# Edge expansion in chunk pairs: paired loads and stores, one-hot matrices compared from broadcast destinations, bucket numbers read mid-group, first edge layer in half-height matmuls

## The chip, the cores and the metric

The kernel runs on one core of one Trainium2 chip. The metric is the device time of one execution in microseconds. A core has a matrix engine (PE, with its weight loads shown apart as PEld), a vector engine (DVE), a scalar engine (ACT), GpSimd (POOL), the queue engine SyncE (SP), and 16 DMA engines that all queues share.

## What is computed

A graph network on 6250 nodes of 256 values and 200,000 edges sorted by destination, twice a graph layer and twice a feed-forward layer. The two edge sums that matter here, from the first graph layer, and the edge weights of the second:

```python
a_in = jax.ops.segment_sum(feat_in[src] * iw[:, None], dst, num_segments=N)
a_out = jax.ops.segment_sum(feat_out[dst] * ow[:, None], src, num_segments=N)
...
r = jax.nn.silu(edge_rbf @ M1)
r = jax.nn.silu(r @ M2)
r = jax.nn.silu(r @ M3)
tpw = (r @ M4).reshape(-1, 4, C)
```

`edge_rbf` is 16 values an edge, the hidden width is 64, and `tpw` has 256 values an edge.

## The kernel before

The program is a row of stages. The change is in the stage called expand (`expand_stage`, tiles named `exp_...`) and, in one place, in the message stage (`message_stage`, tiles `msg_...`). Every engine's instructions stand in an order written by hand, and engines wait for each other by semaphores.

Edges are worked on in chunks of 128, one edge in each partition. There are 1664 chunks, four to a group called a quad, so 416 quads; both chunks of a pair lie in the same bucket of 128 destination nodes, and chunks of a bucket whose edges run out are filled with edges that are sent to a dump area. Expand does two things side by side.

**Spreading.** For a quad, SP reads each chunk's offset from a table (`value_load`, L815) and loads 128 records of 8 words (L817: sources, destination, weights, place) into `rec`, which has 8 quads of buffers. DVE (`prepare`, L903 to L923, two quads ahead) subtracts the bucket's base from the destinations (L910) and compares the result with a row of counts, which gives a one-hot matrix `which` for each chunk (L916). PE transposes it (`turn_which`, L1092), ACT copies the transpose to `whichT` (`turn_out`, L989), PE multiplies it by the projected node values of the bucket (`spread_pair`, L1103; the bucket's number comes from `buckets`, L1151, a table read on PE's own queue at the start of each quad), ACT scales the product into `out_row` (L1000), which has 4 quads of buffers, and POOL sends the 128 rows of 1056 bytes of each chunk to their places in `sent_rows` (L838, a scatter with indices).

**Edge network.** `EdgeMlp` takes 1000 edges at a time (a group: 8 chunks of 125 edges in 125 partitions, 200 groups; one group goes beside two quads, so the last 16 quads have none). ACT loads the edges' rows for 32 chunks at a time (L476, 125 partitions), PE turns them (L447) and applies three layers (L453, L460) with ACT's Silu between them, then the last one (`pe_weigh`, L468), DVE scales the result into `out` (L544), which has 4 buffers, and ACT stores the whole group, 8448 bytes in each of 125 partitions, to `edge_w` (`act_store`, L491). The message stage loads `edge_w` again, chunk by chunk (L1689, L1691), beside POOL's gathers (L1705).

PE's order within a quad is: bucket numbers, transposes for the next quad, first pair of the spreading, a layer, a piece of the weighing, second pair, a layer or an input, another piece of the weighing.

Of the kernel before, what the change touches and what calls it, by code (L numbers as in the profile page):

```python
# [11 lines left out]
P = 128  # L12
# [131 lines left out]
class Sorter:  # L144
# [38 lines left out]
    def tables_on_vector(self, dve):  # L183
# [6 lines left out]
        for n in range(4):  # L190
# [5 lines left out]
            if side == "dst":  # L196
                link(nc.vector.tensor_scalar(K.base[:, here], K.ps[3][:, 0:PART], float(TILES - 1), float(P),
                                             ALU.min, ALU.mult))
                at = K.row["off"]
# [16 lines left out]
    def count_on_tensor(self, pe, tables=True):  # L216
# [20 lines left out]
        per = 3 if self.side == "dst" else 1  # L237
# [159 lines left out]
class EdgeMlp:  # L397
# [7 lines left out]
    def __init__(self, nc, s, K, arena, take, source, table, A):  # L405
# [26 lines left out]
        self.low, self.high = K.ps[4], K.ps[5]  # L432
        self.weight_part = K.psum[:, 6:8, 0:DIM]
# [9 lines left out]
    def pe_attr(self, pe, g, k):  # L443
        pe.wait_ge(self.attr_ready, g + 1)
        if not (isinstance(g, int) and g == 0):
            pe.wait_ge(self.acted[0], g)
# [32 lines left out]
    def act_note(self, act, i, k):  # L479
# [3 lines left out]
        if not (isinstance(i, int) and i == 0 and k < self.OUT):  # L483
            act.wait_ge(self.stored[k % self.OUT], 32 * i + 16 * (k // self.OUT))
# [3 lines left out]
    def act_store(self, act, g, k):  # L488
        act.wait_ge(self.evacuated, g * 4 + 4)
# [8 lines left out]
    def act_silu1(self, act, g):  # L498
        act.wait_ge(self.layer[0], g + 1)
        self.nc.scalar.activation(self.hid[0].rearrange("p (j t) -> p j t", t=EP),  # L500
                                  self.low.rearrange("p (j t) -> p j t", t=P)[:, :, 0:EP],
# [35 lines left out]
    def dve_evacuate(self, dve, i, k, p):  # L537
        b, c = k // 4, (k % 4) * self.GROUP + 2 * p
        if p == 0:
            dve.wait_ge(self.scale_ready, i * 2 + b + 1)  # L540
            if not (isinstance(i, int) and i == 0 and k < self.OUT):
                dve.wait_ge(self.stored[k % self.OUT], 32 * i + 16 * (k // self.OUT))
# [15 lines left out]
def intake(nc, s, K, A, rows_dst, flat, rows_copied):  # L558
# [8 lines left out]
    with nc.Block() as block:  # L567
# [31 lines left out]
        def _(pool):  # L599
# [4 lines left out]
            nc.gpsimd.iota(K.dump[:, :], pattern=[[P, DUMPS]], base=SENT_ROWS, channel_multiplier=1,  # L604
                           allow_small_or_imprecise_dtypes=True)
# [101 lines left out]
def expand_stage(nc, K, A, x0, h, feat_in, rows_dst, flat, rows_copied, records, sent_rows, edge_w, kept):  # L707
# [6 lines left out]
    RECS = 8  # L714
    with stage(nc, "exp") as s:
# [11 lines left out]
        def take(*shape):  # L727
# [11 lines left out]
        which = take(2, QUAD, P)  # L739
# [6 lines left out]
        far = s.sb("far", [P, REC])  # L746
# [13 lines left out]
         f_ready, prepared, localised, stepped, matched, turned, turned_out, spread, spread_out, kept_written) = (  # L760
# [1631 lines left out]
```

## Time and profile before

| | us |
|---|---|
| median of three runs | 11278.98 (11262.58 to 11295.62) |
| the profiled execution | 11340.59 |
| its span, first to last instruction | 11339.0 |
| expand's loop, first record load to last | 989.1 to 4050.7 |
| message stage, first gather to last | 7826.9 to 10217.6 |

The busy shares over the whole span (PE 67%, DVE 54%, ACT 28%, POOL 46%) are averages over stages with different limits. The profile cuts the span into 40 slices of 283 us; expand's loop is slices 4 to 14. The DMA row of a window is the mean over the 16 engines, and says nothing of how evenly they are loaded.

### The profile page before, as it was taken

How to read it: one execution, taken by the hardware profiler on the slowest of the kernel's cores; microseconds unless marked ns; L12 is line 12 of the kernel's file. 1: busy time of each engine (PE TensorE's matmuls, PEld its weight loads, DVE VectorE, ACT ScalarE, POOL GpSimd, SP SyncE). 2: the span in 40 equal slices, each digit the busy share in tenths (PEclk: the TensorE clock that was granted, in tenths of full speed). 3: DMA queues.
4: the chain of work that ended last, by engine and by line, in shares of the span. 5: the costliest groups of instructions: out<-in, count | busy, mean ns of one | idle time of the engine just before them, and what ended most of it. 6: DMA issues, size and time to landing. Idle time of an engine off the chain costs nothing. (4 is left out here: it accounts for less than half of the span.)

```text
span 11339.0 us, 159115 instructions
## 1 busy us (share of the span) xinstructions
PE 7633.9 (67%) x30911; PEld 5404.9 (48%) x30912; DVE 6129.8 (54%) x15408; ACT 3142.9 (28%) x9318; POOL 5171.2 (46%) x5011
## 2 busy tenths in 40 slices
PE   0255777777777757777777568996777676663284
PEld 0123444444444446555565336663555555553153
DVE  3795333333333446666666233335888888875413
ACT  0002444444444410000000122222555555541021
POOL 0002455455555567777777100003777777770000
PEclk9567888888888879999999888998999999997597
DMA  5102444444444456666666521005666666663212
GB/s 195 53 34 99 148 155 146 149 153 150 152 155 152 155 172 206 202 201 206 206 204 203 144 74 51 29 23 164 183 190 185 184 184 183 183 175 102 92 47 81
DMA packets 1005529, 1635.29 MB, mean 144 GB/s; under 512 B 360431, under 2 KB 769505, under 8 KB 953049
## 3 DMA queue, kind: packets, MB, share of 16 engines
q0 software_dynamic: 241296, 667.87, 20.0%
q1 hardware_dynamic: 697565, 700.80, 19.8%
q10 hardware_dynamic: 66448, 264.59, 6.2%
q14 instruction: 191, 1.56, 0.0%
q8 instruction: 29, 0.48, 0.0%
HBM read 1057.41 MB, written 604.08 MB: 147 GB/s over the span
## 5 line engine op out<-in xcount | busy, mean ns | idle before, releaser
L1705 POOL DMA_INDIRECT msg_got<-up,msg_index x1664 | 1884.7, 1133 | 2041.8 <-DVE msg_index L1717 1543.1
L838 POOL DMA_INDIRECT sent_rows<-exp_second_half x1664 | 1615.1, 971 | 2458.6 <-ACT exp_second_half L1000 1999.2
L1216 POOL DMA_INDIRECT pair_got<-feat_in,pair_index x1664 | 1661.7, 999 | 552.7 <-issue 451.9
L1803 PE MATMUL psum<-msg_first,msg_same 128*128 128x256 f32 x3328 | 1113.9, 419 | 767.6 <-DVE msg_second L1742 734.7
L1784 ACT ACTIVATE msg_xsh<-msg_got,msg_row 128x64 f32<-128x64 f32 x4992 | 1236.8, 334 | 1221.4 <-DMA msg_got<-up,msg_index 1204.0
L1292 PE MATMUL psum<-pair_got,pair_pick_in 128*128 128x256 f32 x3328 | 893.6, 415 | 556.8 <-DMA pair_got<-feat_in,pair_index 556.4
L1803 PEld LDWEIGHTS psum<-msg_first,msg_same 128*128 128x128 f32 x3328 | 647.8, 205 | 1016.8 <-DVE msg_acc L1749 857.7
L544 DVE TENSOR_TENSOR exp_first_half<-psum,exp_second_half 125x512 f32<-125x512 f32 x800 | 553.5, 692 | 982.3 <-PE psum L468 980.1
L1803 PE MATMUL psum<-msg_second,msg_same 128*128 128x256 f32 x3328 | 1062.8, 403 | 0.0
L1292 PEld LDWEIGHTS psum<-pair_got,pair_pick_in 128*128 128x128 f32 x3328 | 652.6, 204 | 771.9 <-DMA pair_got<-feat_in,pair_index 685.5
L468 PE MATMUL psum<-exp_second_half,exp_first_half 64*125 64x256 f32 x3200 | 616.8, 465 | 573.8 <-DVE exp_first_half L544 573.7
L1103 PE MATMUL psum<-exp_fo,exp_second_half 128*128 x3328 | 956.6, 414 | 0.1
L1283 PE MATMUL psum<-pair_sent,pair_pick_out 128*128 128x256 f32 x3328 | 812.3, 388 | 75.5 <-DVE pair_pick_out L1241 75.5
L1000 ACT ACTIVATE exp_second_half<-psum,exp_second_half 128x256 f32<-128x256 f32 x1664 | 698.8, 471 | 431.2 <-PE psum L1103 427.2
L1103 PEld LDWEIGHTS psum<-exp_fo,exp_second_half 128*128 128x128 f32 x3328 | 636.5, 207 | 221.8 <-issue 164.2
L1283 PEld LDWEIGHTS psum<-pair_sent,pair_pick_out 128*128 128x128 f32 x3328 | 655.0, 197 | 174.4 <-DVE pair_pick_out L1241 71.4
L1803 PEld LDWEIGHTS psum<-msg_second,msg_same 128*128 128x128 f32 x3328 | 682.8, 205 | 108.6
L468 PEld LDWEIGHTS psum<-exp_second_half,exp_first_half 64*125 64x125 f32 x3200 | 260.0, 199 | 904.8 <-DVE exp_first_half L544 574.5
L1385 ACT ACT_TABLE_LOAD x7 | 9.0, 1283 | 2294.8 <-DVEq L1396 2294.0
L1249 DVE TENSOR_TENSOR pair_acc_in<-pair_acc_in,psum 128x256 f32 x832 | 348.9, 419 | 392.6 <-PE psum L1292 364.9
L910 DVE TENSOR_TENSOR exp_second_half<-exp_second_half,base 128x4 f32 (+1 forms) x416 | 65.2, 157 | 880.7 <-DMA exp_second_half<-records 762.1
L1249 DVE TENSOR_TENSOR pair_acc_out<-pair_acc_out,psum 128x256 f32 x832 | 347.7, 418 | 340.8 <-issue 323.8
(376 smaller groups left out, 11821.4 us busy)
## 6 DMA issues: line engine op xcount, KB each, us to landing
pair_sent<-sent_rows SPq DMA_DIRECT2D x208, 1056.0 KB
msg_row<-edge_w SPq DMA_DIRECT2D x1664, 132.0 KB
edge_w<-exp_first_half ACTq DMA_DIRECT2D x200, 1031.2 KB
sent_rows<-exp_zero SPq DMA_DIRECT2D x101, 264.0 KB, 4.7
exp_second_half<-records SPq DMA_DIRECT2D x1664, 4.0 KB
sent_rows<-exp_second_half POOLq DMA_INDIRECT x1664
pair_got<-feat_in,pair_index POOLq DMA_INDIRECT x1664
msg_got<-up,msg_index POOLq DMA_INDIRECT x1664
```

The lines of the kernel that those rows point to most:

```text
L468: ins = self.nc.tensor.matmul(self.weight_part[0:EP, n, :], self.hid3[k % 2][C * n:C * n + C, p * EP:(p + 1) * EP], self.m4[C * n:C * n + ...
L544: self.nc.vector.tensor_tensor(self.out[k % self.OUT][:, 2 * p:2 * p + 2, 0:DIM].rearrange("p n (a d) -> p n a d", d=C), self.weight_part[ ...
L838: nc.gpsimd.indirect_dma_start(out=sent_rows[:, :], out_offset=bass.IndirectOffsetOnAxis(ap=place_i[:, h % RECS, c:c + 1], axis=0), in_=ou ...
L1000: nc.scalar.activation(out_row[:, h % RING, c, 0:DIM], K.ps[2 + p][:, m * DIM:(m + 1) * DIM], ACT.Copy, scale=rec[:, h % RECS, c, R_OW:R_O ...
L1103: ins = nc.tensor.matmul(K.ps[2 + p][:, m * DIM:(m + 1) * DIM], whichT[:, h % 2, c * P:(c + 1) * P], fo[:, where[p], :], start=True, stop= ...
L1216: nc.gpsimd.indirect_dma_start(out=got[:, QUAD * h + c, :], out_offset=None, in_=feat_in[:, :], in_offset=bass.IndirectOffsetOnAxis(ap=ind ...
L1249: TT(acc[:, where[p], :], acc[:, where[p], :], K.ps[bank][:, 0:DIM], ALU.add).then_inc(added, 1)
L1283: ins = nc.tensor.matmul(K.ps[4 + (2 * h + p) % 4][:, 0:DIM], pick_out[:, h % 2, c, :], sent[:, h // 2, h % 2 * QUAD + c, 0:DIM], start=(m ...
L1292: ins = nc.tensor.matmul(K.ps[(2 * h + p) % 4][:, 0:DIM], pick_in[:, h % 2, c, :], got[:, QUAD * h + c, :], start=(m == 0), stop=(m == 1))
L1705: nc.gpsimd.indirect_dma_start(out=got[:, QUAD * h + c, :], out_offset=None, in_=table[:, :], in_offset=bass.IndirectOffsetOnAxis(ap=index ...
L1784: ins = nc.scalar.activation(xsh[:, h % 2, c, a, :], got[:, QUAD * h + c, C * (a + 1):C * (a + 2)], ACT.Copy, scale=row[:, h, c, DIM + SH1 ...
L1803: ins = nc.tensor.matmul(K.ps[(2 * h + p) % 8][:, 0:DIM], same[:, h % 2, c, :], terms.rearrange("p k d -> p (k d)"), start=(n == 0 and k = ...
```

## The change

- **Pairs.** SP reads the offsets of two pairs with one table read (`offsets`) and loads 256 records a pair, two neighbouring edges to a partition (64 bytes), where it read one offset and loaded 128 for each chunk. The message stage loads `edge_w` in the same way. SP's loop in expand now runs over 8 quads.
- **One-hot matrices.** The destinations, as floats, are also stored as one row (`dst_row`). For each pair SP loads 256 of them into all 128 partitions (`lanes_bc`, 1024 bytes in each partition) into `dst_wide`, 4 quads of buffers. DVE compares them with the bucket's base plus the partition's number (`K.lane`, `K.base`) and writes `whichT` itself. `which`, PE's transposes (L1092) and ACT's copies (L989) are gone.
- **Stores.** `act_store` writes two chunks (2112 bytes in each of 125 partitions), four times a group in place of once.
- **Bucket numbers** are read for the next quad ahead of the second pair.
- **First edge layer.** Its four matmuls take 64 rows of weights each, in place of 128 of which half were zeros, and write two PSUM banks.
- **Order.** DVE prepares a quad after the edge network's work of its turn, where it did so before it; ACT's wait for `prepared` is new, and its notes and stores have moved.

```diff
@@ act_store
+    def act_store(self, act, g, k, p):
+        act.wait_ge(self.evacuated, g * 4 + p + 1)
         act.wait_ge(self.noted, g + 1)
-        act.dma_start(self.table[:, bass.ds(g * self.GROUP, self.GROUP), :],
-                      self.out[k % self.OUT]).then_inc(self.stored[k % self.OUT], 16)
+        act.dma_start(self.table[:, bass.ds(g * self.GROUP + 2 * p, 2), :],
+                      self.out[k % self.OUT][:, 2 * p:2 * p + 2, :]).then_inc(self.stored[k % self.OUT], 16)
@@ pe_layer1
-        for j in range(4):
-            ins = self.nc.tensor.matmul(self.low[:, j * P:j * P + EP], self.m1[:, j, :], self.attrT, start=True, stop=True)
+        for j in range(2):
+            for half in range(2):
+                rows = slice(half * C, half * C + C)
+                ins = self.nc.tensor.matmul(self.first[:, half, j, 0:EP], self.m1[rows, 2 * half + j, :],
+                                            self.attrT[rows, :], start=True, stop=True)
@@ expand_stage, SP
+            def turn(i, first=False):
+                for h in range(RECS):
+                    n = i * RECS + h
+                    if not first:
+                        sp.wait_ge(spread_out, (n - RECS + 1) * QUAD)
+                        hold(sp)
+                    if not (first and h < WIDE):
+                        sp.wait_ge(matched, n - WIDE + 1)
+                        hold(sp)
+                    for p, off in enumerate(offsets(nc, sp, K, n * QUAD)):
+                        sp.dma_start(dst_wide[:, h % WIDE, p, :], lanes_bc(dst_row[bass.ds(off, PAIR)])).then_inc(
+                            wide_loaded[h % WIDE], 16)
+                        sp.dma_start(rec[:, h, 2 * p:2 * p + 2, :],
+                                     records[bass.ds(off, PAIR), :].rearrange("(p c) w -> p c w", c=2)).then_inc(rec_loaded[h], 16)
@@ prepare
+                dve.wait_ge(wide_loaded[h % WIDE], LOAD * (QUADS // WIDE) * i + LOAD * (h // WIDE + 1))
+                if not (isinstance(i, int) and i == 0 and h < 2):
+                    dve.wait_ge(spread, n * 2 - 2)
+                TT(whichT[:, h % 2, :].rearrange("p (a m e) -> p a m e", m=2, e=P), dst_wide[:, h % WIDE, :, :].rearrange(
+                    "p a (e m) -> p a m e", m=2), bc(K.base[:, here].rearrange("p (a m) -> p a m", m=2).unsqueeze(3), [P, 2, 2, P]),
+                   ALU.is_equal).then_inc(matched, 1)
...
-                TT(which[:, h % 2, :, :], bc(K.count[:, 0:P].unsqueeze(1), [P, QUAD, P]),
-                   bc(local_all[:, here].unsqueeze(2), [P, QUAD, P]), ALU.is_equal).then_inc(matched, 1)
@@ message_stage, SP
-                    for c in range(QUAD):
-                        at = sp.value_load(K.tab[K.row["off"]:K.row["off"] + 1, bass.ds(i * SLOTS + QUAD * h + c, 1)],
-                                           min_val=0, max_val=EDGES)
-                        sp.dma_start(row[:, h, c, :], edge_w[bass.ds(at, P), :]).then_inc(loaded[h], 16)
+                        hold(sp)
+                    for p, at in enumerate(offsets(nc, sp, K, i * SLOTS + QUAD * h)):
+                        sp.dma_start(row[:, h, 2 * p:2 * p + 2, :],
+                                     edge_w[bass.ds(at, PAIR), :].rearrange("(p c) w -> p c w", c=2)).then_inc(loaded[h], 16)
```

SP's rows in expand's loop before, two of a quad's four chunks; a row that begins with ISA or REGISTER_ALU is register work, and what an instruction waits for stands in brackets:

```order
L815 TENSOR_LOAD tab [waits exp_spread_out]
L815 ISA x2
L817 ISA
L817 DMA exp_second_half<-records 128x8
L815 TENSOR_LOAD tab
L815 ISA x2
L817 ISA
L817 DMA exp_second_half<-records 128x8
```

And after, a whole quad:

```order
L825 REGISTER_ALU [waits exp_spread_out]
L1164 ISA [waits exp_matched]
L1164 TENSOR_LOAD tab
L828 REGISTER_ALU
L828 DMA exp_second_half<-dst_row 128x256
L830 ISA
L830 DMA exp_second_half<-records 128x16
L828 REGISTER_ALU
L828 DMA exp_second_half<-dst_row 128x256
L830 ISA
L830 DMA exp_second_half<-records 128x16
```

SP issues as many DMAs a quad as it did, with one table read in place of four, and has a second wait ahead of them.

ACT's rows between two quads of expand's loop before, where the store of a group stands once in two quads:

```order
L1000 ACTIVATE exp_second_half<-psum,exp_second_half 128x256
L485 ACTIVATE exp_first_half<-exp_second_half 125x8x8 [waits exp_mlp_stored2,exp_mlp_meta_ready]
L495 REGISTER_ALU
L496 ACTIVATE exp_first_half<-psum 128x125 [waits exp_mlp_turned]
L489 ISA
L491 ISA [waits exp_mlp_noted,exp_mlp_evacuated]
L491 DMA edge_w<-exp_first_half 125x2112
L988 REGISTER_ALU
L989 ACTIVATE exp_second_half<-psum 128x512 [waits exp_turned]
L996 ACTIVATE exp_second_half<-exp_second_half 128x4 [waits exp_sent2]
```

And after, where two stores stand at the end of every quad:

```order
L1023 ACTIVATE exp_second_half<-psum,exp_second_half 128x256
L498 REGISTER_ALU
L499 ACTIVATE exp_first_half<-psum 128x125 [waits exp_mlp_turned]
L492 ISA
L494 ISA [waits exp_mlp_noted,exp_mlp_evacuated]
L494 DMA edge_w<-exp_first_half 125x528
L492 REGISTER_ALU
L494 ISA [waits exp_mlp_noted,exp_mlp_evacuated]
L494 DMA edge_w<-exp_first_half 125x528
L1016 REGISTER_ALU
L1019 ACTIVATE exp_second_half<-exp_second_half 128x4 [waits exp_sent2,exp_prepared]
```

The copy of the transposes (L989) is gone, and between the last scaling of a quad and the first of the next ACT now has two DMA issues with waits of their own in every quad.

## Rows read from the trace of the kernel before

**Rows 1.** Who waited longest in expand's loop: engine, what, releaser, us, times, longest.
```profile
ACT exp_second_half L989 <- PE psum L1092: 988.7, 406, 16.3
POOL sent_rows L838 <- ACT exp_second_half L1000: 985.2, 276, 16.0
...
DVE exp_second_half L910 <- DMA exp_second_half<-records: 753.6, 96, 16.3
```

**Rows 2.** The same view for SP's queue in that loop: its longest wait.
```profile
SPq L815 <- ACT exp_second_half L1000: 9.0, 15, 1.3
```

**Rows 3.** SP's instructions of lines 817 and 815: count, ns min/median/max, first and last start.
```profile
L817 SPq DMA_DIRECT2D exp_second_half<-records x1664: 294/333/8303, 989.1 to 4050.7; - x185
...
L815 SPq TENSOR_LOAD <-tab x1664: 262/455/3417, 987.8 to 4050.0; - x185
```

**Rows 4.** Busy time in windows: us, PE, PEld, DVE, ACT, POOL busy (count), PE clock, DMA share, GB/s.
```profile
945.00:980.00 35.00, 0.00 (x0) 0.00 (x0) 0.00 (x0) 0.00 (x0) 0.00 (x0) 0.50 0.31 133
1100.00:3900.00 2800.00, 2111.28 (x9895) 1344.69 (x9895) 1068.96 (x4017) 1274.06 (x3174) 1447.36 (x1493) 0.88 0.47 151
...
8000.00:10100.00 2100.00, 1473.98 (x5821) 1162.20 (x5822) 1754.45 (x3639) 1082.29 (x4368) 1656.31 (x1456) 0.94 0.64 185
```

**Rows 5.** DMA queues in the window 1100 to 3900: packets, MB, time as share of 16 engines.
```profile
q0 software_dynamic: 71596, 201.72, 22.9%
q10 hardware_dynamic: 30218, 214.57, 19.9%
q1 hardware_dynamic: 214629, 6.20, 4.1%
```

**Rows 6.** The same view for the window 3770 to 3800.
```profile
q0 software_dynamic: 1020, 2.89, 31.6%
q10 hardware_dynamic: 427, 2.81, 24.1%
q1 hardware_dynamic: 2107, 0.06, 3.8%
```

**Rows 7.** The same view for 135 to 165; last an issue: xcount, KB, us to landing.
```profile
q1 hardware_dynamic: 3956, 7.42, 64.0%
q10 hardware_dynamic: 1884, 1.86, 18.6%
...
sent_rows<-exp_zero SPq DMA_DIRECT2D x29, 264.0 KB, 6.0
```

**Rows 8.** DVE in order of time: start, us, instruction, in brackets idle time before.
```profile
2369.01 0.16 DVE L910 TENSOR_TENSOR exp_second_half<-exp_second_half,base 128x4 f32 x1 [8.44 <-DMA exp_second_half<-records]
...
2382.37 0.16 DVE L910 TENSOR_TENSOR exp_second_half<-exp_second_half,base 128x4 f32 x1 [9.01 <-DMA exp_second_half<-records]
```

**Rows 9.** Busy time of line 838 alone (POOL's sends) in three windows.
```profile
1014.00:1070.00 56.00, 38.24 (x40) 0.99 0.50 157
...
4006.00:4060.00 54.00, 41.10 (x42) 0.87 0.45 149
...
3770.00:3800.00 30.00, 21.35 (x23) 1.00 0.59 192
```

**Rows 10.** Groups by line: busy, mean ns, idle before and its releaser.
```profile
L1705 POOL DMA_INDIRECT msg_got<-up,msg_index x1664 | 1884.7, 1133 | 2041.8 <-DVE msg_index L1717 1543.1 <-issue 498.7
L1216 POOL DMA_INDIRECT pair_got<-feat_in,pair_index x1664 | 1661.7, 999 | 552.7 <-issue 451.9 <-DVE pair_index L1228 100.8
L838 POOL DMA_INDIRECT sent_rows<-exp_second_half x1664 | 1615.1, 971 | 2458.6 <-ACT exp_second_half L1000 1999.2 <-issue 459.1 <-DMA sent_rows<-exp_second_half 0.3
...
L989 ACT ACTIVATE exp_second_half<-psum 128x512 f32<-128x512 f32 x416 | 248.4, 597 | 997.0 <-PE psum L1092 989.5 <-issue 7.5
```

**Rows 11.** PE's and DVE's lines 1151, 197 and 875: count, ns min/median/max, first and last start.
```profile
L1151 PEldq TENSOR_LOAD <-tab x416: 520/1104/3859, 1012.4 to 4054.2; - x139
...
L197 DVE TENSOR_SCALAR base<-psum x4: 569/569/570, 514.7 to 530.9; 128x416 f32<-128x416 f32 x4
...
L875 DVE CAST exp_second_half<-exp_second_half x1: 994/994/994, 562.2 to 562.2; 125x1600 f32<-125x1600 int32 x1
```

More of the change, by code:

```diff
@@ L236, in count_on_tensor @@
         PART = CHUNKS // 4
-        per = 3 if self.side == "dst" else 1
+        per = 4 if self.side == "dst" else 1
         for n in range(4):
@@ L714, in expand_stage @@
     RECS = 8
+    WIDE = 4
     with stage(nc, "exp") as s:
@@ L738, in expand_stage @@
         rec = take(RECS, QUAD, REC)
-        which = take(2, QUAD, P)
+        dst_wide = take(WIDE, 2, PAIR)
         whichT = take(2, QUAD * P)
@@ L940, in turn @@
                             mlp.dve_attr(dve, i, k + 4)
+                    j, q = ahead(i, h, 2)
+                    if not isinstance(j, int) or j < LAPS_X:
+                        prepare(j, q)
             for h in range(2):
@@ L1005, in turn @@
                     k, g = h // 2, i * 8 + h // 2
-                    n = (h + 1) % QUADS
-                    after = (i, h + 1) if h + 1 < QUADS else (i + 1, 0)
-                    last = isinstance(i, int) and i == LAPS_X - 1 and h == QUADS - 1
-                    if not last:
-                        turn_out(*after)
                     spread_of(i, h, 0)
@@ L1017, in turn @@
                             mlp.act_silu1(act, g + 2)
+                        if not (isinstance(i, int) and i == 0 and k == 0) and more(i, k, -1):
+                            for p in range(2, 4):
+                                mlp.act_store(act, g - 1, (k - 1) % 8, p)
+                        if more(i, k, 0):
+                            mlp.act_note(act, i, k)
                         if k % 4 == 0 and more(i, k, 8):
@@ L1084, in _ @@
             pe.wait_ge(mlp.scaled, 1)
-            def turn_which(i, h):
-                n = i * QUADS + h
-                pe.wait_ge(matched, n + 1)
-                if not (isinstance(i, int) and i == 0 and h < 2):
-                    pe.wait_ge(turned_out, n - 1)
-                for c in range(QUAD):
-                    ins = nc.tensor.transpose(K.ps[h % 2][:, c * P:(c + 1) * P], which[:, h % 2, c, :], K.ident[:, :])
-                ins.then_inc(turned, 1)
             def spread_pair(i, h, p, where):
@@ L1109, in turn @@
                     k, g = h // 2, i * 8 + h // 2
-                    after = (i, h + 1) if h + 1 < QUADS else (i + 1, 0)
-                    last = isinstance(i, int) and i == LAPS_X - 1 and h == QUADS - 1
-                    where = buckets(nc, pe, K, "dst", i * SLOTS + QUAD * h)
-                    if not last:
-                        turn_which(*after)
+                    if h == 0:
+                        where = buckets(nc, pe, K, "dst", i * SLOTS)
                     spread_pair(i, h, 0, where)
@@ L1143, in _, with offsets, lanes_bc @@
             mlp.pe_attr(pe, 2, 2)
-            turn_which(0, 0)
             laps(pe, turn)
+def offsets(nc, eng, K, at):
+    row = K.row["off"]
+    return nc.values_load_multi_w_load_instructions(
+        K.tab[row:row + 1, bass.ds(at, 2, 2)], engines=[eng.engine], min_val=0, max_val=EDGES,
+        skip_runtime_bounds_check_because="the offsets are clipped to the number of edges where they are made")[1]
+def lanes_bc(vec):
+    return vec.rearrange("(a d) -> a d", a=1).broadcast_to([P, vec.shape[0]])
 def buckets(nc, eng, K, side, at):
```

94 lines of the change are left out of this document (48 added, 46 removed).

## The prediction

> **What bounds the kernel now.** I read the waits of expand's loop first, since every large part of the change is there. DVE waits 753.6 us for the records in only 96 waits, up to 16.3 us each, and ACT's 988.7 us and POOL's 985.2 us stand behind it [rows 1]. Seen from DVE the loop lacks records. Then SP, which issues them: it waits for the buffers only 9.0 us [rows 2], so it is never ahead by its 8 quads. Its table reads take 0.455 us at the median, and a record load's issue 0.333 us at the median but up to 8.3 [rows 3]. That looks as if SP's issuing were the bound, and 4 issues a quad that become cheaper would then free the loop. I don't believe it, for the long issues need a cause.
>
> The cause is in the DMA engines. While only the 125-row store of the records runs (945 to 980), the mean share is 0.31 of 16 engines, that is 5 of them, full, at 133 GB/s [rows 4]. The edge network's stores also have 125 rows. Take them to be on 5 fixed engines too: in 1100 to 3900 their queue q10 holds 19.9% of 16 engines, which is 63.7% of five; POOL's sends (q0, 22.9%) and SP's loads (q1, 4.1%) are spread over all, so the five are 90.7% busy and the other eleven 27% [rows 5]. A records load has a sixteenth of its rows on each engine, so it lands when the slowest of the five has served it: DVE waits for records 8.44 us, and 13 us later 9.01 us again [rows 8]. I read SP's long issues as the same backlog, seen from the front.
> The Trainium skill has the rule for it (DMA: Bandwidth & Descriptors, on why a DMA increments its semaphore by 16): a queue engine's DMA is split over the largest number up to 16 that divides the slowest dimension, always the lowest-numbered engines. 125 rows give 5. By that rule the trace's 0.31 agrees, and it speaks against this change, as the new stores keep 125 rows.
>
> **Two quads (one group) on the five engines, before.** POOL sends 1493 times in those 2800 us [rows 4], 4 a quad: 7.50 us a quad, 15.0 a group. 90.7% of that is 13.6 us of work on each of the five.
>
> **The same after.**
> - Stores. Bytes and rows stay; 100 descriptors of 2112 bytes an engine in place of 25 of 8448. Price of 2112 bytes: 64.0% of 16 x 30 us over 7.42 MB, so 87 ns each (24.2 MB per ms of an engine) [rows 7]. Price now: 19.9% of 16 x 2800 us for 214.57 MB, 24.1 MB per ms [rows 5]. So 0; the page's means hide contention, and in the worst case smaller pieces cost some 7% of 8.7 us: +0 to +0.6, I take +0.3.
> - `dst_wide`: 2 quads x 2 loads x 128 rows of 1024 bytes over 16 engines, 32 packets an engine. q10 of [rows 7] moves 1024-byte rows: 18.6% of 480 us over 1.86 MB, 49 ns each. +1.6 us. All 128 rows read the same kilobyte, which no row prices in a quiet stretch; double is my upper end, +3.1.
> - Records: half as many packets, twice as long each. 4.1% of 16 x 2800 us over 214,629 packets is 8.6 ns; 32 of an engine's 64 fall away, -0.2 to -0.3.
>
> Sum 13.6 + 0.3 + 1.6 - 0.3 = 15.2 us a group. It is more than the 15.0 that a group takes today. Whether the loop gets faster hangs on how full the five engines can be kept. Today's 0.907 is a mean over rushes and stalls. In the rush 3770 to 3800 the sum is 77.1 + 31.6 + 3.8 = 112% [rows 6] (packets of different queues overlap on an engine, so it can exceed 100), and POOL sends 23 times, a quad in 5.2 us [rows 9]. I read the stalls as small loads that queue behind 8448-byte rows. With pieces of a quarter of the size the loads on the same engines should come round sooner, so that DVE no longer starves, and the stores, which have 4 buffers of a group, take up the slack. I take 1.05, between 0.907 and 1.12, nearer to the rush: 15.2 / 1.05 = 14.5 us a group, 7.24 a quad. Over the 400 quads that have edge work: 400 x (7.50 - 7.24) = -104 us. The last 16 quads have no stores and already run at POOL's pace, 42 sends in 54 us, 5.1 a quad [rows 9]; nothing changes there. Ends: 1.12 gives 13.6, -280 us; 0.907 gives 16.8, +350 us; `dst_wide` doubled adds 1.5 / 1.05 x 200 = 290 us.
>
> **What is off that path, and its price there is 0.**
> - SP: 3 of 4 table reads go, 3 x 0.455 us at the median a quad [rows 3], a wait for `matched` comes. SP's queue holds nothing else. If the five engines did not bind, this and what follows would be the gain (rival A).
> - PE loses the transposes and, mid-group, the stall of a 1.104 us table read [rows 11]; the half-height layer saves at most a half of its matmuls. ACT loses 0.597 us a quad [rows 10]. All run below 80% busy in that window: PE 2111 of 2800, ACT 1274, DVE 1069 [rows 4]. The cover is the DMA backlog. What is next if it is gone is POOL: 0.971 us a send and 0.3 between them [rows 10], 5.1 a quad, seen in the first and last stretches [rows 9].
> - DVE's compare has as many elements, and reads every second word: 0 to +0.3 us a quad, hidden at 38% busy. It now waits for PE's second pair two quads back; behind it on DVE is the rest of `prepare`, for which POOL and now ACT wait. DVE's order (edge work first) keeps that wait short.
> - ACT's two issues a quad with waits for `evacuated`: behind them stand the scalings for POOL. DVE has finished those pieces a turn earlier. Price 0 to what rival B says.
> - Message stage: POOL is its bound, busy 1656 of 2100 us [rows 4] with 498.7 of issue gaps in all and no long waits [rows 10]. SP's relief hides. Its gathers cost 1.133 us where the pair stage's cost 0.999; were all of it due to the number of row loads, halving these could give back half of 1664 x 0.134, 111 us. DVE is also busier there (1754 of 2100), which stays. I take -5, ends 0 and -110.
> - Before the loop, on DVE: one more cast like L875, 0.99 us, and 4 more steps like L197 of 0.57 [rows 11], with some memsets: +5. The store of `dst_row` (6400 bytes x 125 rows) hides behind 300 us of ranking.
>
> Sum: -104 - 5 + 5 = -104 us. Against the profiled execution's 11340.59 that is 11236; this execution stands 61.6 above the median of the runs, so by the runs 11279 - 104 = 11175.
>
> **Rivals.**
> A. SP's issuing is the bound, not the five engines. For it: SP waits 9.0 us in 3060 [rows 2]. Then POOL's 5.1 is next, 400 x (7.50 - 5.1) = -960 us, 10320. Against it: 15.2 us of work a group cannot be done in 10.2 by five engines unless they run at 149%. The store rows would have to land on other engines than the 0.31 says. 3%.
> B. Slower: the five engines don't get fuller. The point from which it decides is an occupancy of 15.2 / 15.0 = 1.01: below it every group takes longer than now. A place where it would come from is ACT: four DMAs of 25 rows an engine pile up where one did, and an issue may then block as SP's does (8.3 us, [rows 3]), with the scalings for POOL behind it in ACT's queue, or SP's loads still stand behind the stores. At 0.95 a group takes 16.0: +200 us, 11480; at today's 0.907 +350, 11630. 28%.
> C. No change: occupancy 1.00 to 1.03, so between +40 and -48 us, 11230 to 11320. Against it is only that nothing picks this value. 15%.
> D. The loop runs at the rush's 1.12 and the message stage gives something: -280 to -390, about 10950. For it: the rush is real and lasts 30 us. Against: it is the fullest stretch I found, and one in which the backlog grows. 12%.
>
> **How the numbers follow.** Forecast (occupancy 1.03 to 1.09) 42%, A 3%, B 28%, C 15%, D 12%. The likeliest case's own range is 11070 to 11230. The range that should hold 8 in 10 leaves out A, the far half of D and the upper third of B: 10980 to 11500. A measurement of this kernel can tell about 0.3%, 34 us, from no change. Faster by more: forecast, A and D, 57%; within: C, 15%; slower: B, 28%.
>
> **What the profile after would show.** Queue q10 at the same MB with four times the packets; q10 x 16/5 + q0 + q1 at 1.05 in the middle of expand, where it is 0.907 now. DVE's wait for records and `dst_wide` in many short pieces in place of 96 long ones; SP at last waiting for `matched`. POOL's sends at 7.2 us a quad, and 5.1 in the last 16. If POOL runs at 5.1 all through, A is right and my reading of the 0.31 wrong. If ACT's store issues last microseconds while the sum stays at 0.9, it is B. What would make the forecast wrong without a rival is the price of 128 rows that read one kilobyte.

## The result and the profile after

| | before | after |
|---|---|---|
| median of 5 runs (us) | 11295.62 (11262.58 to 11332.11) | 11191.48 (11177.96 to 11208.67) |
| profiled execution (us) | 11340.59 | 11177.96 |
| POOL's sends in expand, first to last start (us) | 1018.0 to 4076.7 | 1026.7 to 3973.9 |
| message stage's gathers, first to last start (us) | 7826.9 to 10217.6 | 7737.7 to 10063.0 |

The changed kernel takes 0.9906 of the time before, 95% interval 0.9879 to 0.9934: 104 us less. The forecast was 11175. The two profiled executions lie 162.6 us apart, since the one of before stands 45.0 us above its median (it isn't one of the five, and slower than all of them) and the one of after 13.5 below. The terms below that are differences of the two traces are therefore up to 58.5 us too large in all. The two stages of the change and the start come to -168 us, so by these traces the rest of the kernel took 6 us more, not less.

Busy time in the windows of [rows 4]: us, PE, PEld, DVE, ACT, POOL busy (count), PE clock, DMA share, GB/s.
```profile
945.00:980.00 35.00, 0.00 (x0) 0.00 (x0) 4.04 (x4) 0.00 (x0) 0.00 (x0) 0.50 0.32 129
1100.00:3900.00 2800.00, 2074.09 (x8730) 1150.01 (x8729) 1105.26 (x4187) 1017.50 (x2921) 1520.69 (x1561) 0.87 0.61 195
8000.00:10100.00 2100.00, 1463.54 (x5959) 1157.28 (x5957) 1789.80 (x3711) 1103.17 (x4452) 1613.22 (x1480) 0.96 0.62 187
```
In the middle of expand POOL sends 1561 times where it sent 1493: 8 a group, so 14.35 us a group in place of 15.0, or 7.18 a quad. No compute engine is full: PE has the most, 2074 of 2800 us, POOL 1521. The last sends, which have no stores beside them, go at POOL's own pace, as before (below, line 854 alone): 47 in 61 us, 5.2 us a quad.
```profile
3899.00:3960.00 61.00, 46.73 (x47) 0.76 0.75 197
```

The DMA queues in 1100 to 3900, as [rows 5]: packets, MB, time as a share of 16 engines.
```profile
q0 software_dynamic: 74892, 211.00, 23.4%
q10 hardware_dynamic: 107471, 223.78, 22.0%
q1 hardware_dynamic: 224700, 108.72, 15.9%
```
Packet time is the sum of the times that the packets of a queue took. The stores' queue q10 has its bytes in 3.6 times the packets. 22.0% of 16 engines is 70.4% of five; with q0 and q1 the five are at 109.7% of packet time, where they were at 90.7%. Times 14.35 us that is 15.7 us of packet time a group, against 13.6 before and 15.2 forecast.

The longest waits of expand's loop, as [rows 1], and SP's own, as [rows 2]: us, times, longest (the first row holds 1022.6 us from before POOL's first send).
```profile
POOL sent_rows L854 <- ACT exp_second_half L1023: 1939.7, 380, 1022.6
DVE exp_first_half L546 <- PE psum L471: 1608.9, 685, 8.7
...
PE psum L1115 <- ACT exp_second_half L1023: 670.8, 270, 8.0
ACT exp_second_half L1019 <- issue: 618.7, 160, 15.3
...
ACT exp_first_half L488 <- issue: 386.2, 116, 8.5
```
```profile
SPq L61 <- DVE exp_second_half L930: 1190.3, 331, 14.2
```
DVE's 753.6 us for records are gone. SP, whose waits for its buffers were 9.0 us, now waits 1190.3 us for `matched`: it is ahead. In its place ACT stands still for 1004.9 us behind "issue", time in which it waits for nothing that the profile shows. POOL waits for ACT as long as it did (917 us from its first send on, 985 before), and PE now waits for ACT too. The rows of the issues themselves say why (count, ns min/median/max, first and last start; the line of the stores is 494, of `dst_wide` 828, of SP's table read 1164, whose row takes in the message stage):
```profile
L494 ACTq DMA_DIRECT2D edge_w<-exp_first_half x800: 268/2096/8081, 1032.6 to 3893.3; - x160
```
```profile
L828 SPq DMA_DIRECT2D exp_second_half<-dst_row x832: 332/333/2673, 1000.7 to 3938.4; - x167
```
```profile
L1164 SPq TENSOR_LOAD <-tab x832: 460/472/3288, 999.4 to 10042.4; - x167
```
ACT issued 200 whole stores in 0.27 us each before, by that kernel's row:
```profile
L491 ACTq DMA_DIRECT2D edge_w<-exp_first_half x200: 268/269/297, 1034.6 to 4000.9; - x100
```
Now it issues 800 pieces, and half of them hold it 2.1 us or more. SP's issues, up to 8.3 us long in [rows 3], end at 2.7 for `dst_wide` and 2.9 for the records. The blocking has gone from SP to ACT.

The message stage's gathers (1093 ns in the mean, where they were 1133, [rows 10]):
```profile
L1731 POOL DMA_INDIRECT msg_got<-up,msg_index x1664: 940/989/1743, 7737.7 to 10063.0; - x185
```
The stage from first to last gather is 2325.3 us where it was 2390.7.

### The profile page after: what moved, and what is told of

Its sections match the earlier page's. It is cut to its first block and busy times, and to the rows that moved or that the text cites. A ratio compares the mean times of both kernels' runs of the same rounds, so it can differ in the third digit from the quotient of the medians.

```text
span 11176.3 us, 146233 instructions
## 1 busy us (share of the span) xinstructions
PE 7455.2 (67%) x29247; PEld 5098.7 (46%) x29248; DVE 6129.2 (55%) x15415; ACT 2813.4 (25%) x8902; POOL 5123.7 (46%) x5012
## 5 line engine op out<-in xcount | busy, mean ns | idle before, releaser
L1731 POOL DMA_INDIRECT msg_got<-up,msg_index x1664 | 1819.5, 1093 | 2041.3 <-DVE msg_index L1743 1544.6
L1829 PE MATMUL psum<-msg_first,msg_same 128*128 128x256 f32 x3328 | 1086.7, 410 | 734.8 <-DVE msg_second L1768 707.4
L1115 PE MATMUL psum<-exp_fo,exp_second_half 128*128 x3328 | 1054.4, 446 | 720.2 <-ACT exp_second_half L1023 670.8
L1115 PEld LDWEIGHTS psum<-exp_fo,exp_second_half 128*128 128x128 f32 x3328 | 662.5, 216 | 1165.1 <-issue 1099.6
L463 PE MATMUL psum<-exp_first_half,exp_second_half 128*128 128x500 f32 x800 | 537.5, 761 | 1.4 <-ACT exp_first_half L503 0.7
L1263 DVE TENSOR_SCALAR pair_pick_in<-count,pair_local_all,pair_iw_all 128x128 f32<-128x128 f32 x1664 | 470.9, 363 | 48.2 <-PE psum L1309 22.6
```

The costliest lines, as they stand in the source:

```text
L1115: ins = nc.tensor.matmul(K.ps[2 + p][:, m * DIM:(m + 1) * DIM], whichT[:, h % 2, c * P:(c + 1) * P], fo[:, where[p], :], start=True, stop= ...
L1731: nc.gpsimd.indirect_dma_start(out=got[:, QUAD * h + c, :], out_offset=None, in_=table[:, :], in_offset=bass.IndirectOffsetOnAxis(ap=index ...
L1829: ins = nc.tensor.matmul(K.ps[(2 * h + p) % 8][:, 0:DIM], same[:, h % 2, c, :], terms.rearrange("p k d -> p (k d)"), start=(n == 0 and k = ...
```

## The experiments

Twelve kernels, each timed against the kernel before in the same session (its median there was 11280 to 11300 us). "The five" are the DMA engines that the 125-row stores use. Windows and queues are those of 1100 to 3000, in which a group is eight of POOL's sends. In the diffs `...` marks what is left out; where stores are split, the counts of `stored` that others wait for follow.

| kernel | us | ratio, 95% interval |
|---|---|---|
| before, stores over 16 engines | 10750.09 | 0.9523 (0.9498 to 0.9548) |
| before, stores in four pieces | 11370.34 | 1.0088 (1.0053 to 1.0122) |
| changed, whole stores | 11377.06 | 1.0074 (1.0047 to 1.0101) |
| changed, stores over 16 engines | 10396.34 | 0.9212 (0.9185 to 0.9240) |
| changed, message loads single | 11236.46 | 0.9959 (0.9939 to 0.9979) |
| changed, `dst_wide` loaded twice | 11411.18 | 1.0108 (1.0080 to 1.0136) |
| before, record loads paired | 10966.80 | 0.9720 (0.9692 to 0.9749) |
| before, paired, 16 engines | 10393.92 | 0.9206 (0.9179 to 0.9233) |
| the same, message loads paired | 10353.83 | 0.9165 (0.9123 to 0.9208) |
| before, paired, four pieces | 11224.39 | 0.9931 (0.9906 to 0.9957) |
| changed, 16 engines, bucket numbers at the quad's start | 10404.21 | 0.9205 (0.9165 to 0.9246) |
| changed, pieces together | 11232.82 | 0.9943 (0.9927 to 0.9959) |

### Do five engines bind?

The kernel before, with each store as two DMAs, of 112 and of 13 rows:
```diff
-        act.dma_start(self.table[:, bass.ds(g * self.GROUP, self.GROUP), :],
-                      self.out[k % self.OUT]).then_inc(self.stored[k % self.OUT], 16)
+        for rows in (slice(0, 112), slice(112, EP)):
+            act.dma_start(self.table[rows, bass.ds(g * self.GROUP, self.GROUP), :],
+                          self.out[k % self.OUT][rows]).then_inc(self.stored[k % self.OUT], 16)
```


> The kernel before, with each store of a group made as two DMAs, rows 0 to 111 and rows 112 to 124, so that the rows can go to 16 and 13 DMA engines in place of 5. Theory (five DMA engines bind expand's loop): a quad goes from 7.42 us to between POOL's 5.1 and 5.6, so 400 x 1.8 to 2.3, -720 to -920 us against before, about 10480. Rival (SP's issuing binds): the table reads and issues of SP are as many as before, and only its long issues can go, 0 to -300 us.

Measured: 10750 us, 530 less for one line, where some 800 were expected. Its window (columns as above) and the stores' queue:
```profile
1100.00:3000.00 1900.00, 1679.76 (x8280) 1078.32 (x8278) 908.30 (x3363) 1061.39 (x2659) 1224.76 (x1250) 0.95 0.62 187
```
```profile
q10 hardware_dynamic: 29153, 180.23, 32.3%
```
1250 sends are 6.08 us a quad. This is shown: what held the kernel before was the stores' share of a few engines. The Trainium skill (DMA: Bandwidth & Descriptors, on why a DMA increments its semaphore by 16) has the engine count as the largest number up to 16 that divides the rows, so 5 for 125 and 16 for 112. The traces agree for 125, with a share of 0.31 in [rows 4]; here q10 alone has 32.3% of 16 engines, which would be 103% of five, so its rows are on more than five. That it is 16 of them no run shows. But the loop stops at 6.08, not at POOL's 5.1, and SP does not wait at all in that window. SP is the second bound.

The same edit on the four pieces of the changed kernel:


> The changed kernel, with each of the four stores of a group made as two DMAs, rows 0 to 111 and 112 to 124. Theory: the five engines' bound goes, a quad takes POOL's 5.1 to 5.5 us, -670 to -830 us against the changed kernel, about 10440, and ACT's issues are short. Rival: ACT's eight issues a group cost more than the engines give, no gain.

Measured: 10396 us, 795 less than the changed kernel. The window:
```profile
1100.00:3000.00 1900.00, 1736.72 (x8312) 991.50 (x8310) 1049.15 (x3969) 974.76 (x2769) 1450.91 (x1474) 0.96 0.84 272
```
1474 sends, 5.16 us a quad: POOL's pace. With the five engines out of the way the change as a whole is worth 10750 to 10396, 354 us, where with them it is worth 104.

### Is it the size of the pieces?

The forecast said that small loads starve behind rows of 8448 bytes. First the kernel before with only its stores in pieces:
```diff
+        for p in range(4):
+            act.dma_start(self.table[:, bass.ds(g * self.GROUP + 2 * p, 2), :],
+                          self.out[k % self.OUT][:, 2 * p:2 * p + 2, :]).then_inc(self.stored[k % self.OUT], 16)
```


> The kernel before, with each store of a group made as four DMAs of two chunks (2112-byte rows), issued one after the other at the place of the one; 125 rows each. Theory (small loads starve behind 8448-byte rows): the five engines get as full as after, 1.09, with 14.0 us of work a group, so 6.4 us a quad: -400 us against before, 10890, and DVE's long waits for records go. Rival (the size of the pieces is nothing, the pairing of the loads made the gain): within 50 us of before.

Measured: 11370 us, 90 slower than before: neither the -400 of the theory nor the rival's "within 50". DVE's wait for records in 1100 to 3000 is shorter (510.6 us before) but still there, and ACT now stands behind its issues (waits: us, times, longest):
```profile
ACT exp_second_half L990 <- issue: 487.0, 113, 13.2
DVE exp_second_half L911 <- DMA exp_second_half<-records: 374.7, 83, 16.2
```
Smaller pieces alone bring no time. Then the changed kernel with one whole store a group, after its last piece:
```diff
-                            for p in range(2, 4):
-                                mlp.act_store(act, g - 1, (k - 1) % 8, p)
+                            mlp.act_store(act, g - 1, (k - 1) % 8, 3)
...
-                        if more(i, k, 0):
-                            for p in range(2):
-                                mlp.act_store(act, g, k, p)
```


> The changed kernel, with each group stored as one DMA of 8448-byte rows when its last piece is ready. Theory: the loads starve again, occupancy back at 0.91 with 15.4 us of work a group, 8.5 us a quad, +500 us against the changed kernel, 11700; and ACT's store issues are short again. Rival (the pieces only block ACT): 0 or faster than the changed kernel.

Measured: 11377 us, 186 more than the changed kernel. DVE waits for `dst_wide` as it once did for records:
```profile
DVE exp_second_half L930 <- DMA exp_second_half<-dst_row: 454.2, 63, 11.0
```
So in the changed kernel the pieces do help; size 186, not the 500 expected. Both runs together say that the starving is not a matter of the size alone, so I went for the other candidate, SP.

### Is it SP?

The kernel before with its record loads paired, two DMAs and one table read a quad, the order of the edges kept, no `dst_wide`, whole stores:
```diff
-                    for c in range(QUAD):
-                        off = sp.value_load(K.tab[K.row["off"]:K.row["off"] + 1, bass.ds(i * SLOTS + QUAD * h + c, 1)],
-                                            min_val=0, max_val=EDGES)
-                        sp.dma_start(rec[:, h % RECS, c, :], records[bass.ds(off, P), :]).then_inc(rec_loaded[h % RECS], 16)
+                    for p, off in enumerate(offsets(nc, sp, K, i * SLOTS + QUAD * h)):
+                        sp.dma_start(rec[:, h % RECS, 2 * p:2 * p + 2, :],
+                                     records[bass.ds(off, PAIR), :].rearrange("(c p) w -> p c w", c=2)).then_inc(rec_loaded[h % RECS], 16)
```


> The kernel before, with only its record loads paired: one DMA of 256 rows of 64 B for two chunks, two DMAs and one table read (of two numbers) a quad in place of four and four. No dst_wide, whole stores. The packets are the same, so if the five engines bind alone it stays at 11280 within 35 us (15.0 us a group). If SP's flat-out issuing is what keeps the five engines at 0.907 (it could not run ahead of the backlog), the loop gets to 1.0 or more: 13.6 us a group, 11000, down to 10900 at 1.05.

Measured: 10967 us, 324 less than before and 225 less than the whole change. SP waits for its buffers now, and DVE still for records now and then:
```profile
SPq L1151 <- ACT exp_second_half L1000: 408.4, 190, 6.6
```
```profile
DVE exp_second_half L910 <- DMA exp_second_half<-records: 351.5, 50, 13.4
```
The queues:
```profile
q0 software_dynamic: 55500, 156.36, 26.2%
q10 hardware_dynamic: 23491, 166.63, 22.7%
q1 hardware_dynamic: 156803, 4.76, 4.5%
```
and its window:
```profile
1100.00:3000.00 1900.00, 1570.35 (x7638) 1003.44 (x7639) 818.70 (x3107) 982.97 (x2449) 1117.76 (x1155) 0.93 0.53 173
```
1155 sends are 13.2 us a group, with the five at 3.2 x 22.7 + 26.2 + 4.5 = 103.3%: still 13.6 us of packet time a group. The packets of data are the same (q1 has 136 a send in all, before 144), and the five engines are fuller. Of the kernel before, then, two things hold at once: the five engines do the work, and SP's four table reads and four issues a quad keep it from running ahead. That they idle because SP's loads come late after each blocked issue is my reading; no run shows single engines. Table reads and issues were cut together here, so their shares aren't told apart.

The same on the kernel with stores over 16 engines:


> The same paired record loads on the kernel before with its stores as 112 and 13 rows (10750 us, SP never waiting, 6.08 us a quad). If SP's table reads and issues are the bound there, this kernel comes to POOL's pace, 5.1 to 5.2 us a quad, 10396 or, as it has no dst_wide to load, a little less, 10370 to 10420 less the message stage's 65 us, so 10435 to 10485; SP then waits for spread_out. If the matrices compared in place of the transposes are what brings the changed kernel from 10750 to 10396, it stays at 10700 or more.

Measured: 10394 us; 1485 sends in 1900 us, POOL's pace (it waits 5.1 us for ACT in all of the window), PE's clock 1.00:
```profile
1100.00:3000.00 1900.00, 1897.28 (x9839) 1231.77 (x9837) 1041.93 (x3994) 1260.73 (x3156) 1439.29 (x1485) 1.00 0.73 221
```
In the loop alone, from POOL's first send to its last, the kernel with 16 engines takes 2490.7 us, with paired loads 2131.1, and the changed kernel with 16 engines 2145.3. So all that the change gives the loop on 16 engines is had by pairing the record loads; `dst_wide`, the compare in all partitions and PE's saved transposes add nothing there. (The changed kernel's message stage is 39 us shorter than this one's, and its start and the stages between are 28 longer; that the two totals agree to 2 us is chance.)

### What does dst_wide cost?

The changed kernel, each `dst_wide` load made a second time into tiles that nothing uses (DVE waits for both):


> The changed kernel, with each load of dst_wide made a second time into tiles that nothing uses. It prices dst_wide. Each of the five engines gets 32 packets of 1024 B a group more, at the 53 ns that they took in the changed kernel 1.7 us a group. If the five engines bind and are as full as they can be (1.095), the loop takes 200 x 1.7 / 1.095 = 310 us more, 11500. If SP's issues (four more a group of 0.33 us) or nothing binds, the second load hides: 11190 to 11260. A price by latency (the load lands later, DVE waits for it) would show as DVE's wait for dst_row and +500 or more.

Measured: 11411 us, 220 more. 984 sends, 15.45 us a group. The queues:
```profile
q1 hardware_dynamic: 213656, 133.80, 31.1%
q10 hardware_dynamic: 68259, 142.25, 19.6%
q0 software_dynamic: 47115, 132.73, 18.5%
```
The five are at 112.3%, so 17.35 us of packet time a group: 1.65 more than in the changed kernel, where the row of 49 ns gives 1.6. But that is a net figure. The loads' own queue q1 went from 2.27 to 4.80 us a group, 79 ns for each further packet, while q0 fell by 0.5 and q10 by 0.4 with the same bytes. The time grows by 1.1 us a group, less than 1.65, since the five get fuller still.

Then the pieces without `dst_wide`, that is the four-piece store on the kernel with paired loads:


> The kernel before with paired record loads (10967 us with whole stores, 13.2 us a group, the five engines at 103%) and each store in four pieces of 2112-byte rows, issued together. No dst_wide. If pieces help once SP can run ahead, as in the changed kernel (whole stores there cost 186 us more), this is 100 to 200 us faster than 10967: 10770 to 10870, the five engines at 107 to 110%. If the pieces only help against dst_wide's loads, or only when they are issued two by two, it stays at 10967 within 40 or gets slower.

Measured: 11224 us, 257 slower than with whole stores, where 100 to 200 less was the theory. Its window (1058 sends, 14.4 us a group), its queues, its longest waits on ACT and POOL, and the stores' issues:
```profile
1100.00:3000.00 1900.00, 1513.23 (x7008) 942.14 (x7006) 747.69 (x2847) 824.92 (x2247) 1040.01 (x1058) 0.90 0.56 158
```
```profile
q0 software_dynamic: 50839, 143.23, 28.2%
q10 hardware_dynamic: 73163, 152.55, 23.4%
q1 hardware_dynamic: 143731, 4.36, 4.3%
```
```profile
ACT exp_second_half L990 <- issue: 774.1, 132, 13.4
POOL sent_rows L838 <- ACT exp_second_half L1001: 606.4, 257, 10.5
```
```profile
L492 ACTq DMA_DIRECT2D edge_w<-exp_first_half x529: 268/1050/9211, 1099.3 to 2992.6; - x177
```
And the changed kernel with its four pieces issued together, to tell the place of the issues from their size:
```diff
-                            for p in range(2, 4):
+                            for p in range(4):
                                 mlp.act_store(act, g - 1, (k - 1) % 8, p)
...
-                        if more(i, k, 0):
-                            for p in range(2):
-                                mlp.act_store(act, g, k, p)
```


> The changed kernel, with its four pieces of a group issued together after the last one (where the whole store of the 11377 us kernel stands) in place of two by two as they come ready. Four pieces together cost 257 us on the kernel before with paired loads (10967 to 11224, ACT blocked 774 us in 1900 by one burst of issues a group); on the changed kernel pieces two by two gain 186 us over the whole store. If the place of the issues decides (two short bursts in place of one long one), this kernel loses the 186 us and the 257 on top, 11380 to 11600. If what decides is that pieces let dst_wide's loads through, it stays at 11191 to 11230.

Measured: 11233 us, 41 more than two by two and 144 less than whole. Of the 186 us the size of the pieces makes 144, the place of their issues 41.

What the pieces do is seen in the waits of 1100 to 3000, in us (DVE's for its loads, records or `dst_row`; ACT's behind "issue"; POOL's for ACT):

| kernel | sends | DVE for loads | ACT issue | POOL for ACT |
|---|---|---|---|---|
| before, whole | 1007 | 510.6 | 6.0 | 646.5 |
| before, four pieces | 1018 | 374.7 | 487.2 | 650.7 |
| paired, whole | 1155 | 351.5 | 2.0 | 439.2 |
| paired, four pieces | 1058 | 0 | 774.1 | 606.4 |
| changed, whole | 1001 | 648.2 | 16.2 | 662.1 |
| changed, pieces together | 1040 | 0 | 693.1 | 648.9 |
| changed | 1059 | 0 | 684.1 | 609.0 |

With the loads paired, pieces do end DVE's starving, with `dst_wide` and without it. But the time that ACT then stands behind its own issues is at least as long, and POOL waits for ACT in either case.

The loop alone, POOL's first send to its last (ns, then starts in us), of four kernels: whole stores without `dst_wide`, pieces without it, whole stores with it, pieces together with it:
```profile
L837 POOL DMA_INDIRECT sent_rows<-exp_second_half x1664: 954/960/1505, 1015.9 to 3715.6; - x185
```
```profile
L838 POOL DMA_INDIRECT sent_rows<-exp_second_half x1664: 955/963/1574, 1018.0 to 3978.8; - x185
```
```profile
L854 POOL DMA_INDIRECT sent_rows<-exp_second_half x1664: 954/960/1474, 1028.5 to 4155.8; - x185
```
```profile
L854 POOL DMA_INDIRECT sent_rows<-exp_second_half x1664: 954/960/1477, 1029.1 to 4023.4; - x185
```
That is 2700, 2961, 3127 and 2994 us; the changed kernel has 2947. With whole stores, going over to `dst_wide` costs 427 us, and DVE waits for it. With pieces it costs 33: with paired loads and pieces of 125 rows the loop takes 2947 to 2994 us, with `dst_wide` loaded once or not at all. (The kernels with `dst_wide` also have the compare in all partitions and no transposes, so the 427 are those edits together.) What sets the 2950 I can't say from these runs. In packet time the five do not bind alone: pieces without `dst_wide` show 107.4% at 14.4 us a group, 15.4 us of packet time for the same bytes that are 13.6 whole. ACT's blocked issues, with POOL's scalings behind them, are in every kernel with pieces of 125 rows and in none with whole stores; that they are what sets it is argued, not shown.

### The message stage and PE

The changed kernel with four DMAs and four table reads a quad for `edge_w` again:


> The changed kernel, with the message stage's loads of edge_w undone: four DMAs of 128 rows x 1056 elements a quad and four table reads in place of two and one, from the same addresses. The message stage was forecast at -5 us and measured 65 us shorter by the profiles. If the row loads are the cause, this kernel is 40 to 65 us slower than the changed one (its message stage back at about 2390 us, the gather of POOL back from 1093 ns to 1133 ns), 11230 to 11256. If the 65 us come from elsewhere (the clock, the layout), it stays at 11191 within 35 us.

Measured: 11236 us, 45 more. The message stage runs from 7746.5 to 10121.4, 2374.9 us, against 2325.3, and its gathers are back at 1123 ns in the mean. And pairing alone, in the old order of edges and with the same packets, on the fastest kernel so far:


> The kernel before with paired record loads and stores of 112 and 13 rows (10394 us), and now also the message stage's edge_w loads paired, in the old order of the edges (256 rows of 4224 B a DMA, two DMAs and one table read a quad in place of four and four; the packets are the same). If what gave the message stage its 45 to 65 us is SP's number of DMAs and table reads, it comes to 10330 to 10350. If it was the permuted order, in which a partition's two rows lie side by side in DRAM, this stays at 10394 within 30.

Measured: 10354 us, 40 less, and the best of all. The gathers of that kernel, to set beside [rows 10]:
```profile
L1713 POOL DMA_INDIRECT msg_got<-up,msg_index x1664: 942/1023/2842, 6891.3 to 9223.4; - x185
```
2332.1 us, against 2378.3 of the kernel without it. The count of DMAs and table reads gives the 40 us; the new order of the edges isn't needed for them. The traces of all fourteen kernels bear it out: the stage takes 2358 to 2391 us in the seven with single message loads (2373 in the mean) and 2325 to 2345 in the seven with paired ones (2336). The two traces of before and after are the ends of these ranges, so their 65 us overstate it.

PE's bucket numbers, read at the quad's start again on the changed kernel with 16 engines, where nothing but POOL's pace covers them:
```diff
-                    if h == 0:
-                        where = buckets(nc, pe, K, "dst", i * SLOTS)
+                    where = buckets(nc, pe, K, "dst", i * SLOTS + QUAD * h)
```


> The changed kernel with stores of 112 and 13 rows (10396 us, POOL's pace, PE 91% busy in expand), with PE's bucket numbers read at each quad's start again, in place of the middle of the quad before. The DMA backlog that hid PE's edits is gone here. If POOL's pace hides a table read of PE (0.5 to 1.2 us a quad, 416 quads), it stays at 10396 within 30. If PE is close enough to be the bound, a stall of 0.5 us a quad on PE shows as up to 416 x 0.5 = 208 us, 10600.

Measured: 10404 us, 8 more, within what can be told from nothing.

## Why the prediction was right, and where it was not

The time was forecast at 11175 and came at 11191, and -104 us came as -104. That it fits so closely is luck: three parts of the sum were off and cancelled, and the mechanism was half of the truth.

The experiments make a path from the kernel before to the changed one. Pairing the record loads gives -324 us; then storing in four pieces at once costs 257; then `dst_wide` with all that goes with it, the message loads included, costs 8; then issuing the pieces two by two gives 41 back. That is -99, against the measured -104. Another order gives other steps (after the pairing, `dst_wide` and the rest with whole stores +410, then the pieces two by two -186), but the gain comes from the pairing in both.

- **Five engines bind.** Right, and shown by the 530 us of the 112-row stores. That the change keeps this bound was right too: 16 engines give it 795 us more.
- **The work of a group, 15.2.** Measured 15.7. The loads' queue q1 rose from 4.1% of 15.0 us to 15.9% of 14.35, +1.67 us, where +1.6 and -0.3 stood. The second load of `dst_wide` adds 1.65 in all but 2.5 on its own queue, so the 49 ns of a quiet stretch confirm only the sum. The -0.3 of the records was worked out as if the packets that stay kept their length, though the same item has them "twice as long each"; pairing alone took q1 only from 0.62 to 0.59 us a group. The stores rose from 9.55 to 10.1, where +0.3 stood with +0.6 as the end.
- **Occupancy 1.05.** Measured 1.097, between the 1.05 taken and the rush's 1.12, which cancels the 0.5 us of the work: 14.35 us a group, 14.5 forecast. But packet time isn't a stock of work, as the step took it to be. Whole and in pieces the same bytes are 13.6 and 15.4 us of it a group, so the quotient of the two has less meaning than I gave it.
- **The loop, -104.** By the traces -112 (2947.2 against 3058.7). By the medians the whole kernel has -104, the message loads account for 45 of it (60 by the ratios to before) and the start gives 9 back, so the loop's share is nearer to -60. The forecast's term was too large by about as much as the next was too small.
- **Message stage, -5.** This is the term that was mis-sized: 45 us by its own undoing, 65 by the traces, inside the ends 0 and -110. I had called SP's relief hidden behind POOL; but the gathers of POOL themselves got shorter (1133 to 1093 ns in the mean, 1123 with it undone), so the stage did.
- **With pieces of a quarter of the size "the loads on the same engines should come round sooner".** This is the step that failed, and it failed in its second half. The loads do come sooner: with paired loads DVE's wait for them goes from 351.5 us to nothing. The occupancy was to turn that into time, and it didn't, since ACT then stands 774 us behind its issues. Alone, pieces cost 90 us (11280 to 11370), and on the kernel with paired loads 257. They save time only in the kernel with `dst_wide`, 186 us. The Trainium skill (DMA: Bandwidth & Descriptors, on queues, rings and completion order) has each engine go round its queues a packet of several descriptors at a time; by that, smaller rows shorten the turn. By DVE's waits it is so where the loads are paired; by the time one pair of runs here goes that way and two go against it, and the measurements decide.
- **SP off the path at price 0, rival A at 3%.** The rival as I put it, SP alone and 10320 us, did not come. But its premise, SP never waits [rows 2], was the most useful row of the profile. SP's relief alone is worth 324 us and is the source of the gain; I set it aside because the long issues "need a cause". They had one, and SP still couldn't get ahead of it.
- **Rival B's ACT.** ACT's issues do block, 2096 ns at the median and 8081 at most, and POOL's scalings do wait behind. The loop got faster all the same, as SP's relief was worth more. The kernel with paired loads and whole stores, in which ACT never blocks, is 225 us faster than the changed one; how much of that is ACT's no run separates.
- **Prologue +5.** POOL's first send came 8.7 us later (1018.0, 1026.7). **PE, ACT and the compare at 0.** For the bucket numbers it is confirmed where their cover is thinnest (8 us). The transposes, ACT's copies and the compare were tried only together with `dst_wide`, where the loop on 16 engines got 14 us longer; the half-height layer was not tried alone.

## What to carry to other kernels

Look first at how many engines each DMA's rows are spread over: 125 rows as 112 and 13 were worth 530 us here, five times the whole change. When an issuing engine never waits, treat its count of table reads and issues as a cost even if another resource seems to explain its long issues; halving the issues and quartering the reads was worth 324 us with the five engines' bound in place. And an edit that helps only beside another part of the same change (the pieces beside `dst_wide`) has to be tried with that part taken out: the best version, 10354 us, has neither. A wait that vanishes is no gain until the next one is looked at: DVE's went to nothing, and ACT's took its place.

## What I had not expected of the hardware

- The size of the stores' rows decides whose issues block. In the kernels with paired loads and whole stores SP's ran up to 15.7 us and ACT's stayed at 0.27; with pieces SP's ended at 2.8 and ACT's ran up to 9.2. The two rows of the paired kernels with whole stores, SP's and ACT's:
```profile
L815 SPq DMA_DIRECT2D exp_second_half<-records x577: 367/422/15732, 1095.9 to 2989.2; - x193
```
```profile
L491 ACTq DMA_DIRECT2D edge_w<-exp_first_half x144: 268/269/292, 1124.6 to 2991.4; - x144
```
- The message stage is 46 to 50 us longer when SP's row loads are 128 rows a DMA in place of 256 (two pairs of traces; 37 between the means of seven and seven), at the same bytes, and it is POOL's gathers that take longer.
- The packet time of a DMA queue isn't fixed by its bytes: whole and in pieces the stores with their neighbours sum to 13.6 and 15.4 us a group, and a second `dst_wide` load adds 2.5 us on its own queue and takes 0.9 off the other two.
- In the kernel with paired loads over 16 engines PE's granted clock is 1.00 through all of 1100 to 3000, 2.4 GHz, at 1897 of 1900 us busy; in the changed kernel, whose PE stands idle in many short waits, it is 0.87 in the mean.
